# A two-layer graph attention kernel: layer 0's attention product in plain fp32 instead of three fp32r products

## The chip, the core and the metric

The kernel runs on one core of one Trainium2 chip. The metric is the device time of one execution in microseconds (us), the median of several runs.

## The reference, cut to what matters

32 graphs of 256 nodes with 256 features each go through two attention layers. Layer 0 has one head and an additive score; layer 1 has eight heads.

```python
# layer 0, per graph
feat_proj = feats @ W_fc + b_fc
logits = (feat_proj @ w_q + b_q) + swap(feat_proj @ w_k + b_k)
masked = logits + (1.0 - adj_mat) * NEG_BIG
masked = where(masked >= 0, masked, 0.01 * masked)
atten = softmax(masked)
x1 = atten @ feat_proj + feats              # the product that the change touches
# layer 1, per graph and head
scores = Q @ K.T / sqrt(32) + a[:, None] + c[None, :] + b_g + log(adj + 1e-9)
out = softmax(scores) @ V + x1
```

## The kernel before

Everything is held transposed where it helps: x1T is [features, nodes], two tiles of 128 partitions. A tensor that goes into an exact product is split into a high part rounded to fp32r and a low part, the rest. `split_product` (line 759) then runs three fp32r matmuls per 128 of the contraction: high x high, high x low, low x high. Layer 0's projection (`project0`), the keys, queries and values of layer 1 and layer 0's attention product (`combine0`, line 800) are made in this way. The scores use stacks that hold the parts along the partitions. The denominators D (line 903) and the weighted values O (line 916) are plain fp32 products, each with 32 stationary columns and 256 moving ones, four of them on the four quadrants of columns. Transposes (lines 787, 797, 847, 872) are fp32 with a 128x128 identity.

For graph k, layer 0 runs so: `project0` writes feat_proj and two extra columns into PSUM tile F; ScalarE copies the high part (`fp_high`, line 448, to fp_hi); VectorE makes the q and k columns (`make_qk`, 613) and the low part (`fp_low`, 620). TensorE spreads the k column over a row (`key_row`, 779), VectorE adds the penalty and finds the largest (`mask`, 625), ScalarE applies the slope and the exponential (`leak`, `exp0`), VectorE and GpSimd normalise (`reciprocal0`, `normalize`, giving p0n), TensorE transposes (`transpose_p0`, 790, into X), ScalarE copies the high part (`p0T_high`, 475, to pT_hi) and VectorE makes the low part (`p0T_low`, 645). `combine0` multiplies, in two groups c = 0 and 1 of the feature tiles, into X; VectorE adds the features (`add_x`, 650), and layer 1 begins with `keys` (809) and `queries`.

The program is a software pipeline over the graphs, unrolled: step k does for each engine a hand-written list of parts of graphs k to k - 6 (`step` in each engine's block). An engine takes its instructions in that order and waits on semaphores. In TensorE's list (line 921), combine0(k - 2, 0) stands behind node_values(k - 3, 1) and before scores_t(k - 5, 2), and combine0(k - 2, 1) behind scores_t(k - 5, 3) and before scores_t(k - 5, 4). In VectorE's list (line 702) p0T_low(k - 2) stands between the second and third `largest` of graph k - 4, and fp_low(k - 1) behind make_qk(k - 1), before largest(k - 4, 6) and mask(k - 1). PSUM tile X serves the key row, the transposes, combine0 and the c and shift rows in turn; tiles are in pairs by k % 2. keys(k, 0) waits for make_qk and fp_low of graph k + 1, since it overwrites F.

Of the kernel before, what the change touches and what calls it, by code (L numbers as in the profile page):

```python
# [5 lines left out]
F32 = mybir.dt.float32  # L6
# [23 lines left out]
def build(nc, xT, adj, adjT, W_fc, b_fc, w_q, b_q, w_k, b_k, W_q, b_q1, W_k, b_k1, W_v, b_v, w_g, b_g, outT):  # L30
    ctx = ExitStack()
    with ctx:
# [3 lines left out]
        def sem(name):  # L36
            return ctx.enter_context(nc.semaphore(name))

        def pair(name, shape, dt=F32):
            return [sb(f"{name}{i}", shape, dt) for i in range(2)]  # L40
# [25 lines left out]
        x_hi, x_lo = pair("x_hi", [P, FT, NODES], F32R), pair("x_lo", [P, FT, NODES], F32R)  # L66
        xb = pair("xb", [P, FT, NODES])
        penalty = pair("penalty", [P, NT, NODES])
        fp_hi, fp_lo = pair("fp_hi", [P, NT, FEAT], F32R), pair("fp_lo", [P, NT, FEAT], F32R)
        qk = pair("qk", [P, NT, 2])  # L70
        masked = pair("masked", [P, NT, NODES])
        top0, top0q, shift0 = pair("top0", [P, NT]), pair("top0q", [P, NT]), pair("shift0", [P, NT])
# [1 line left out]
        p0 = pair("p0", [P, NT, NODES])  # L74
        sum0, rec0 = pair("sum0", [P, NT]), pair("rec0", [P, NT])
        p0n = pair("p0n", [P, NT, NODES])
        pT_hi, pT_lo = pair("pT_hi", [P, NT, NODES], F32R), pair("pT_lo", [P, NT, NODES], F32R)


        x1T = pair("x1T", [P, FT, NODES])  # L80
# [21 lines left out]
        def halves(b):  # L102
            return b.rearrange("p (t n) -> p t n", t=2)
# [14 lines left out]
        stored = [sem(f"out_stored{i}") for i in range(2)]  # L118

        xhi_sb, xlo_sb, xb_sb, penalty_sb = sem("x_hi_ready"), sem("x_lo_ready"), sem("xb_ready"), sem("penalty_ready")  # L120
        fp_ps, qk_sb, fphi_sb, fplo_sb = sem("fp_made"), sem("qk_ready"), sem("fp_hi_ready"), sem("fp_lo_ready")
        krow_ps, masked_sb, top0q_sb, shift0_sb = sem("k_row_made"), sem("masked_ready"), sem("top0q_ready"), sem("shift0_ready")
        leaky_sb, p0_sb, rec0_sb, p0n_sb = sem("leaky_ready"), sem("p0_ready"), sem("rec0_ready"), sem("p0n_ready")
        pT_ps, pThi_sb, pTlo_sb = sem("p0T_made"), sem("p0T_hi_ready"), sem("p0T_lo_ready")
        x1_ps, x1T_sb, x1hi_sb, x1lo_sb, x1b_sb = sem("x1T_made"), sem("x1T_ready"), sem("x1_hi_ready"), sem("x1_lo_ready"), sem("x1b_ready")

        q_ps, qhi_sb, qlo_sb = sem("q_made"), sem("q_hi_ready"), sem("q_lo_ready")
# [294 lines left out]
        def _(act):  # L422
# [22 lines left out]
                    act.wait_ge(fp_ps, count(k - 1))  # L445
                nc.scalar.copy(x_hi[k % 2][:, :, :], x_in[k % 2][:, :, :]).then_inc(xhi_sb, 1)  # L446

            def fp_high(k):
                act.wait_ge(fp_ps, count(k + 1))
                if k >= 2:  # L450
                    act.wait_ge(x1_ps, count(k - 1))
                nc.scalar.copy(fp_hi[k % 2][:, :, :], halves(F[:, :])[:, :, 0:FEAT]).then_inc(fphi_sb, 1)

            def leak(k):
                act.wait_ge(masked_sb, count(k + 1))
# [16 lines left out]
                                              accum_out=sum0[k % 2][:, t:t + 1])  # L472
                op.then_inc(p0_sb, 1)

            def p0T_high(k):
                act.wait_ge(pT_ps, count(k + 1))
                if k >= 2:
                    act.wait_ge(x1_ps, count(k - 1))
                nc.scalar.copy(pT_hi[k % 2][:, :, :], halves(X[:, :])).then_inc(pThi_sb, 1)

            def x1_high(k):
                act.wait_ge(x1T_sb, count(k + 1))
# [61 lines left out]
            def step(k):  # L544
                if k == 0:
                    prepare0()
                if k == 2:
                    prepare1()
                if has(k - 2):
                    shift_0(k - 2)  # L550
                    exp0(k - 2)
                if has(k - 3):
                    q_high(k - 3)
                if has(k - 5):
                    copy_shift(k - 5)
                if has(k - 3):
                    k_high(k - 3)
                if has(k - 6):
                    log_d(k - 6)
                    reciprocal_d(k - 6)  # L560
                if has(k - 2):
                    p0T_high(k - 2)
                if has(k - 5):
                    exp(k - 5, 0)
                    exp(k - 5, 1)
                if has(k - 3):
                    copy_v(k - 3)
                if has(k - 5):
                    exp(k - 5, 2)
                    exp(k - 5, 3)  # L570
                if has(k):
                    x_high(k)
                if has(k - 5):
                    exp(k - 5, 4)
                    exp(k - 5, 5)
                if has(k - 2):
                    x1_high(k - 2)
                if has(k - 1):
                    fp_high(k - 1)
                if has(k - 3):  # L580
                    copy_c(k - 3)
                if has(k - 5):
                    exp(k - 5, 6)
                    exp(k - 5, 7)
                if has(k - 1):
                    leak(k - 1)
# [3 lines left out]
        def _(dve):  # L590
# [20 lines left out]
                dve.wait_ge(s_const, CONSTANTS)  # L611

            def make_qk(k):
                dve.wait_ge(fphi_sb, count(k + 1))
                if k >= 2:
                    dve.wait_ge(leaky_sb, count(k - 1))
                nc.vector.tensor_tensor(qk[k % 2][:, :, :], halves(F[:, :])[:, :, FEAT:FEAT + 2], qk_bias[:, :].unsqueeze(1).to_broadcast([P, NT, 2]),
                                        ALU.add).then_inc(qk_sb, 1)

            def fp_low(k):  # L620
                dve.wait_ge(fphi_sb, count(k + 1))
                nc.vector.tensor_tensor(fp_lo[k % 2][:, :, :], halves(F[:, :])[:, :, 0:FEAT], fp_hi[k % 2][:, :, :].bitcast(F32),
                                        ALU.subtract).then_inc(fplo_sb, 1)

            def mask(k):
                dve.wait_ge(krow_ps, count(k + 1))
# [14 lines left out]
            def reciprocal0(k):  # L641
                dve.wait_ge(p0_sb, count(k + 1))
                nc.vector.reciprocal(rec0[k % 2][:, :], sum0[k % 2][:, :]).then_inc(rec0_sb, 1)  # L643

            def p0T_low(k):
                dve.wait_ge(pThi_sb, count(k + 1))
                nc.vector.tensor_tensor(pT_lo[k % 2][:, :, :], halves(X[:, :]), pT_hi[k % 2][:, :, :].bitcast(F32),  # L647
                                        ALU.subtract).then_inc(pTlo_sb, 1)

            def add_x(k):  # L650
                dve.wait_ge(x1_ps, count(k + 1))
# [50 lines left out]
            def step(k):  # L702
                if k == 0:
                    prepare0()
                if k == 2:
                    prepare1()
                if has(k - 2):
                    add_q(k - 2)
                if has(k - 6):
                    weigh(k - 6, 7)  # L710
                if has(k - 2):
                    reciprocal0(k - 2)
                if has(k - 4):
                    largest(k - 4, 0)
                if has(k - 3):
                    q_low(k - 3)
                    k_low(k - 3)
                if has(k - 6):
                    divide(k - 6)
                if has(k - 4):  # L720
                    largest(k - 4, 1)
                if has(k - 2):
                    p0T_low(k - 2)
                if has(k - 4):
                    largest(k - 4, 2)
                if has(k - 5):
                    weigh(k - 5, 1)
                if has(k - 4):
                    largest(k - 4, 3)
                if has(k - 3):  # L730
                    copy_ac(k - 3)
                if has(k - 5):
                    weigh(k - 5, 3)
                if has(k - 4):
                    largest(k - 4, 4)
                if has(k - 2):
                    add_x(k - 2)
                if has(k - 4):
                    largest(k - 4, 5)
                if has(k - 5):  # L740
                    weigh(k - 5, 5)
                if has(k - 1):
                    make_qk(k - 1)
                    fp_low(k - 1)
                if has(k - 4):
                    largest(k - 4, 6)
                if has(k - 1):
                    mask(k - 1)
                if has(k - 4):
                    largest(k - 4, 7)  # L750
# [3 lines left out]
        def _(pe):  # L754
# [44 lines left out]

            def combine0(k, c):  # L800
                if c == 0:
                    pe.wait_ge(pTlo_sb, count(k + 1))
                    pe.wait_ge(fplo_sb, count(k + 1))
                op = split_product(halves(X[:, :])[:, c, :], (fp_hi[k % 2], fp_lo[k % 2]), (pT_hi[k % 2], pT_lo[k % 2]),
                                   slice(P * c, P * c + P), slice(0, NODES))
                if c == FT - 1:
                    op.then_inc(x1_ps, 1)

            def keys(k, g):
                if g == 0:  # L810
                    if k == 0:
                        pe.wait_ge(s_wlo, 3)
                    pe.wait_ge(x1lo_sb, count(k + 1))

                    if has(k + 1):
                        pe.wait_ge(qk_sb, count(k + 2))
                        pe.wait_ge(fplo_sb, count(k + 2))
                    else:
                        pe.wait_ge(v_sb, count(k))
                        pe.wait_ge(ac_sb, count(k))  # L820
                op = split_product(halves(F_K)[:, g, :], (wk_hi, wk_lo), (x1_hi[k % 2], x1_lo[k % 2]), slice(P * g, P * g + P), slice(0, NODES))
                if g == GROUPS - 1:
                    op.then_inc(k_ps, 1)
# [199 lines left out]
```

## Time and profile before

| | us |
|---|---|
| median of 3 runs | 590.1 (590.0 to 591.48) |
| the profiled execution | 589.38 |
| its span in the profile | 587.6 |
| PE busy | 537.0 |
| DVE busy | 427.0 |
| ACT busy | 406.4 |
| POOL busy | 460.6 |

The profile shows one execution. PE is TensorE, PEld its weight loads (which overlap its matmuls), DVE VectorE, ACT ScalarE, POOL GpSimd and SP the queue of SyncE. The span lies inside the execution's own time; 1.8 us lie around it. A matmul's duration covers its way through the array, so the durations of matmuls behind one another overlap; the chain of waits counts only what each occupies in order. Idle time of an engine that isn't the bottleneck costs nothing.

### The profile page before, as it was taken

The page shows a single profiled execution, that of the slowest core. Times are in us where ns is not written, and L with a number is a line of the kernel's source. Part 1 is how long each engine was busy: PE and PEld are TensorE (multiplying, and loading weights), DVE is VectorE, ACT ScalarE, POOL GpSimd, SP SyncE. Part 2 cuts the span into 40 slices and gives each one's busy share as a digit, 9 for nine tenths or more (in the row PEclk, how much of TensorE's full clock was granted, in tenths as well). Part 3 has the DMA queues.
Part 4 walks back from the last instruction along what each step waited for, and adds up shares of the span by engine and source line. Part 5 has one row for each costly group of instructions (what it writes and reads, how often), then busy time and mean ns, then how long its engine had stood idle before and what let it go on. Part 6 is the DMA issues. An engine that isn't in the chain of part 4 may idle for free.

```text
span 587.6 us, 15734 instructions
## 1 busy us (share of the span) xinstructions
PE 537.0 (91%) x5312; PEld 450.7 (77%) x5312; DVE 427.0 (73%) x912; ACT 406.4 (69%) x904; POOL 460.6 (78%) x683
## 2 busy tenths in 40 slices
PE   1288899999999999999999999999999999999774
PEld 1176888888888888878888888888888888886442
DVE  1236778887888888878888878878887887886542
ACT  1445767778767877777777778777777777775333
POOL 8235788888889888888888898888887899866445
PEclk9999999999999999999999999999999999999879
DMA  6126657656656666756666665676666666546601
GB/s 170 51 56 173 152 133 183 163 153 171 165 152 166 173 156 166 182 144 171 169 165 161 168 166 151 173 179 171 154 155 165 161 172 155 133 125 147 148 19 36
DMA packets 70335, 87.42 MB, mean 149 GB/s; under 512 B 10480, under 2 KB 45680, under 8 KB 70256
## 3 DMA queue, kind: packets, MB, share of 16 engines
q1 hardware_dynamic: 70256, 86.42, 57.8%
q8 instruction: 43, 0.70, 0.5%
q14 instruction: 36, 0.29, 0.2%
HBM read 26.62 MB, written 8.39 MB: 60 GB/s over the span
## 4 chain that ended last, share of the span: by engine, by line
PE 78%; SPq 6%; POOL 4%; issue 4%; DVE 3%; DMA 3%; ACT 2%; POOLq 0%; DVEq 0%; ACTq 0%
PE F L763 27%; PE S L860 11%; PE T L892 10%; PE O L916 8%; PE D L903 8%; PE X L763 8%; SPq L231 5%; PE X L797 3%; DMA stacks<-shift_rows 2%; DVE top L685 1%; POOL stacks L295 1%; PE X L787 1%; PE X L847 1%; PE X L872 1%; POOL pT L383 1%
## 5 line engine op out<-in xcount | busy, mean ns | idle before, releaser
L685 DVE TENSOR_REDUCE top<-S 128x2 f32<-128x512 f32 x256 | 177.1, 692 | 60.2 <-PE S L860 54.4
L383 POOL TENSOR_TENSOR pT<-pT,wT 128x512 f32<-128x512 f32 x128 | 164.3, 1293 | 7.5 <-ACT pT L531 4.2
L860 PE MATMUL S<-stacks 98*128 98x256 f32 x512 | 113.1, 302 | 3.1 <-DVE top L685 2.8
L531 ACT ACTIVATE T<-T 128x512 f32<-128x512 f32 x128 | 75.1, 587 | 46.3 <-PE T L892 46.2
L892 PE MATMUL T<-stacks 100*128 100x256 f32 x512 | 96.3, 290 | 8.2 <-DMA stacks<-shift_rows 4.0
L531 ACT ACTIVATE pT<-T 128x512 f32<-128x512 f32 x128 | 76.1, 595 | 38.6 <-PE T L892 38.5
L693 DVE TENSOR_TENSOR pT<-T,wT 128x512 f32<-128x512 f32 x128 | 87.9, 687 | 8.8 <-ACT T L531 5.3
L860 PEld LDWEIGHTS S<-stacks 98*128 98x128 f32 x512 | 78.8, 191 | 19.8 <-issue 15.2
L892 PEld LDWEIGHTS T<-stacks 100*128 100x128 f32 x512 | 74.2, 189 | 12.2 <-DVE pT L693 5.6
L903 PE MATMUL D<-pT,ones 128*32 128x256 f32 x1024 | 71.0, 396 | 0.9 <-DVE pT L693 0.9
L916 PE MATMUL O<-pT,V 128*32 128x256 f32 x1024 | 68.9, 387 | 0.0
L388 POOL TENSOR_TENSOR y_out<-y_out,x1b 128x512 f32<-128x512 f32 x32 | 41.2, 1287 | 22.2 <-DVE y_out L700 20.0
L916 PEld LDWEIGHTS O<-pT,V 128*32 128x32 f32 x1024 | 30.7, 111 | 24.3 <-POOL pT L383 6.0
L340 POOL TENSOR_TENSOR x_lo<-x1T,x_hi 128x512 fp32r<-128x512 f32 x32 | 41.0, 1283 | 10.0 <-ACT x_hi L487 9.1
L903 PEld LDWEIGHTS D<-pT,ones 128*32 128x32 f32 x1024 | 30.8, 112 | 23.6 <-issue 2.3
L763 PE MATMUL F<-w_hi,x_hi 128*128 128x258 f32 x128 | 37.3, 291 | 12.2 <-POOL x_lo L304 12.2
L304 POOL TENSOR_TENSOR x_lo<-x_in,x_hi 128x512 fp32r<-128x512 f32 x32 | 40.9, 1279 | 2.1 <-ACT x_hi L446 2.1
L700 DVE TENSOR_TENSOR y_out<-O,recD 128x512 f32<-128x512 f32 x32 | 22.1, 692 | 27.9 <-PE O L916 27.9
L457 ACT ACTIVATE leaky<-masked,qk 128x256 f32<-128x256 f32 x64 | 29.1, 503 | 17.0 <-DVE top L631 17.0
L335 POOL TENSOR_SCALAR p0n<-p,rec 128x256 f32<-128x256 f32 x64 | 30.1, 481 | 13.3 <-DVE rec L643 13.3
L763 PE MATMUL X<-pT_hi,fp_hi 128*128 128x256 f32 x128 | 36.5, 285 | 1.4 <-DVE pT_lo L647 1.4
L368 POOL TENSOR_TENSOR top1a<-top,ac 128x16 f32<-128x16 f32 x32 | 6.9, 217 | 39.3 <-DVE top L685 39.3
(98 smaller groups left out, 1510.7 us busy)
## 6 DMA issues: line engine op xcount, KB each, us to landing
stacks<-parts SPq DMA_DIRECT2D x384, 128.0 KB, 2.4
x_in<-in_x SPq DMA_DIRECT2D x32, 256.0 KB, 3.2
adj_nat<-in_adj SPq DMA_DIRECT2D x32, 256.0 KB, 2.9
adj_tr<-in_adj_T SPq DMA_DIRECT2D x32, 256.0 KB, 3.0
out<-y_out SPq DMA_DIRECT2D x32, 256.0 KB, 2.8
stacks<-c_rows SPq DMA_DIRECT2D x32, 16.0 KB
stacks<-shift_rows SPq DMA_DIRECT2D x32, 16.0 KB
w<-in_L_gnn_W_fc SPq DMA_DIRECT2D x1, 256.0 KB, 2.8
```

The source lines that it names most:

```text
L304: nc.gpsimd.tensor_tensor(x_lo[k % 2][:, :, :], x_in[k % 2][:, :, :], x_hi[k % 2][:, :, :].bitcast(F32), ALU.subtract).then_inc(xlo_sb, 1)
L340: nc.gpsimd.tensor_tensor(x1_lo[k % 2][:, :, :], x1T[k % 2][:, :, :], x1_hi[k % 2][:, :, :].bitcast(F32), ALU.subtract).then_inc(x1lo_sb, 1)
L383: nc.gpsimd.tensor_tensor(pT[:, h, :, :], pT[:, h, :, :], wT[k % 2][:, :, :], ALU.mult).then_inc(pooled_sb, 1)
L388: nc.gpsimd.tensor_tensor(y_out[k % 2][:, :, :], y_out[k % 2][:, :, :], x1b[k % 2][:, :, :], ALU.add).then_inc(yout_sb, 1)
L531: nc.scalar.activation(dst, halves(T[h % 2][:, :]), ACT.Exp).then_inc(e_sb, 1)
L685: nc.vector.tensor_reduce(top1[k % 2][:, :, column:column + 1], halves(S[:, :]), AX.X, ALU.max).then_inc(top1_sb, 1)
L693: nc.vector.tensor_tensor(pT[:, h, :, :], halves(T[h % 2][:, :]), wT[k % 2][:, :, :], ALU.mult).then_inc(vectored_sb, 1)
L763: op = pe.matmul(dst, l[:, c, t0], r[:, c, t1], start=(n == 0), stop=(n == len(terms) - 1))
L860: op = pe.matmul(halves(S[:, :])[:, t, :], stacks[k % 2][0:SHIFT_ROW, 0, r, g, P * t:P * t + P], stacks[k % 2][0:SHIFT_ROW, 1, r, g, :], s ...
L892: op = pe.matmul(halves(T[h % 2][:, :])[:, j, :], stacks[k % 2][0:ROWS, 1, r, g, P * j:P * j + P], stacks[k % 2][0:ROWS, 0, r, g, :], star ...
L903: op = pe.matmul(halves(D[:, :])[HD * r:HD * r + HD, g, :], ones[:, :], pT[:, 4 * g + r, j, :], start=(j == 0), stop=(j == NT - 1), tile_p ...
L916: op = pe.matmul(halves(O[:, :])[HD * r:HD * r + HD, g, :], V[k % 3][:, j, HD * h:HD * h + HD], pT[:, h, j, :], start=(j == 0), stop=(j == ...
```

## The change

fp_hi and fp_lo become one fp32 tile, fp; pT_hi and pT_lo become one fp32 tile, p0T. The two ScalarE copies write these at the places in its list where they wrote the high parts. The two VectorE subtractions are gone. combine0 is, for each of its two groups, two plain fp32 matmuls that accumulate over the node tiles j, where there were six fp32r matmuls. What waited for the low parts waits for the copies. The core of the diff:

```diff
-        fp_hi, fp_lo = pair("fp_hi", [P, NT, FEAT], F32R), pair("fp_lo", [P, NT, FEAT], F32R)
+        fp = pair("fp", [P, NT, FEAT])
...
-        pT_hi, pT_lo = pair("pT_hi", [P, NT, NODES], F32R), pair("pT_lo", [P, NT, NODES], F32R)
+        p0T = pair("p0T", [P, NT, NODES])
...
-            def fp_high(k):
+            def copy_fp(k):
                 act.wait_ge(fp_ps, count(k + 1))
                 if k >= 2:
                     act.wait_ge(x1_ps, count(k - 1))
-                nc.scalar.copy(fp_hi[k % 2][:, :, :], halves(F[:, :])[:, :, 0:FEAT]).then_inc(fphi_sb, 1)
+                nc.scalar.copy(fp[k % 2][:, :, :], halves(F[:, :])[:, :, 0:FEAT]).then_inc(fp_sb, 1)
...
-            def p0T_high(k):
+            def copy_p0T(k):
                 act.wait_ge(pT_ps, count(k + 1))
                 if k >= 2:
                     act.wait_ge(x1_ps, count(k - 1))
-                nc.scalar.copy(pT_hi[k % 2][:, :, :], halves(X[:, :])).then_inc(pThi_sb, 1)
+                nc.scalar.copy(p0T[k % 2][:, :, :], halves(X[:, :])).then_inc(p0T_sb, 1)
...
             def make_qk(k):
-                dve.wait_ge(fphi_sb, count(k + 1))
+                dve.wait_ge(fp_sb, count(k + 1))
...
-            def fp_low(k):
-                dve.wait_ge(fphi_sb, count(k + 1))
-                nc.vector.tensor_tensor(fp_lo[k % 2][:, :, :], halves(F[:, :])[:, :, 0:FEAT], fp_hi[k % 2][:, :, :].bitcast(F32),
-                                        ALU.subtract).then_inc(fplo_sb, 1)
...
-            def p0T_low(k):
-                dve.wait_ge(pThi_sb, count(k + 1))
-                nc.vector.tensor_tensor(pT_lo[k % 2][:, :, :], halves(X[:, :]), pT_hi[k % 2][:, :, :].bitcast(F32),
-                                        ALU.subtract).then_inc(pTlo_sb, 1)
...
-                if has(k - 2):
-                    p0T_low(k - 2)
...
                     make_qk(k - 1)
-                    fp_low(k - 1)
...
             def combine0(k, c):
                 if c == 0:
-                    pe.wait_ge(pTlo_sb, count(k + 1))
-                    pe.wait_ge(fplo_sb, count(k + 1))
-                op = split_product(halves(X[:, :])[:, c, :], (fp_hi[k % 2], fp_lo[k % 2]), (pT_hi[k % 2], pT_lo[k % 2]),
-                                   slice(P * c, P * c + P), slice(0, NODES))
+                    pe.wait_ge(p0T_sb, count(k + 1))
+                    pe.wait_ge(fp_sb, count(k + 1))
+                for j in range(NT):
+                    op = pe.matmul(halves(X[:, :])[:, c, :], fp[k % 2][:, j, P * c:P * c + P], p0T[k % 2][:, j, :], start=(j == 0), stop=(j == NT - 1))
...
                         pe.wait_ge(qk_sb, count(k + 2))
-                        pe.wait_ge(fplo_sb, count(k + 2))
+                        pe.wait_ge(fp_sb, count(k + 2))
```

## Rows read from the trace of the kernel before

**Rows 1.** The page: span, busy us (share) xinstructions, 40 slices of PE and granted clock.
```profile
span 587.6 us, 15734 instructions
...
PE 537.0 (91%) x5312; PEld 450.7 (77%) x5312; DVE 427.0 (73%) x912; ACT 406.4 (69%) x904; POOL 460.6 (78%) x683
...
PE   1288899999999999999999999999999999999774
...
PEclk9999999999999999999999999999999999999879
```

**Rows 2.** By stretches: us; busy us (xcount) of PE, PEld, DVE, ACT, POOL; granted clock, DMA.
```profile
310.18:326.35 16.17, 16.17 (x171) 13.86 (x167) 13.17 (x28) 12.53 (x29) 14.08 (x22) 1.00 0.65 165
64.21:521.98 457.77, 454.50 (x4648) 388.25 (x4648) 368.69 (x785) 350.15 (x783) 393.24 (x587) 1.00 0.64 162
```

**Rows 3.** Waits, 66 to 520 us: waiter <- releaser: us in total, times, longest.
```profile
DVE top L685 <- PE S L860: 40.8, 111, 1.5
...
PE T L892 <- DMA stacks<-shift_rows: 3.1, 4, 1.1
```

**Rows 4.** The chain, 300 to 330 us: start us, us occupied, what xcount.
```profile
303.07 0.43 PE S L860 x2
...
307.05 0.23 PE X L872 x2
307.28 0.24 PE S L860 x2
307.53 1.43 PE D L903 x24
308.96 1.29 PE O L916 x24
310.25 0.58 PE X L797 x4
...
313.24 0.71 PE X L763 x6
...
314.67 0.70 PE X L763 x6
```

**Rows 5.** PE in order of time: the first matmul of a combine0 group.
```profile
313.08 0.27 PE L763 MATMUL X<-pT_hi,fp_hi 128*128 128x256 f32 x1
```

**Rows 6.** The page's costliest groups: out<-in, shapes xcount | busy us, mean ns.
```profile
L903 PE MATMUL D<-pT,ones 128*32 128x256 f32 x1024 | 71.0, 396 | 0.9 <-DVE pT L693 0.9
L916 PE MATMUL O<-pT,V 128*32 128x256 f32 x1024 | 68.9, 387 | 0.0
```

**Rows 7.** Line 916 in two stretches from 308.77 us: durations, first and last start.
```profile
L916 PE MATMUL O<-pT,V x8: 379/379/379, 308.8 to 309.0; 128*32 128x256 f32 x8
...
L916 PE MATMUL O<-pT,V x24: 379/379/379, 308.8 to 309.9; 128*32 128x256 f32 x24
```

**Rows 8.** Weight loads by line and form, 300 to 518 us.
```profile
L903 PEld LDWEIGHTS D<-pT,ones 128*32 128x32 f32 x424 | 12.4, 109 | 8.7
...
L763 PEld LDWEIGHTS X<-pT_hi,fp_hi 128*128 128x128 f32 x52 | 9.8, 188 | 0.0
```

**Rows 9.** The chain in the start, 25 to 39 us.
```profile
27.28 0.70 DVE pT_lo L647
...
28.02 2.93 PE X L763 x12
...
33.57 0.69 DVE fp_lo L622
```

**Rows 10.** PE in order of time in the start, with waits: key_row, then graph 3's transposes.
```profile
33.70 0.43 PE L787 MATMUL X<-ident,qk 128*128 128x128 f32 x2 [0.87 <-DVE qk L617]
...
64.21 0.66 PE L797 MATMUL X<-ident,p0n 128*128 128x128 f32 x4 [1.53 <-POOL p0n L335]
```

**Rows 11.** By stretches, as rows 2: the product of graph 0.
```profile
28.00:31.00 3.00, 2.98 (x14) 2.98 (x15) 0.01 (x1) 0.00 (x0) 0.00 (x0) 1.00 0.55 175
```

**Rows 12.** Weight loads in order of time.
```profile
302.00 0.16 PEld L916 LDWEIGHTS O<-pT,V 128*32 128x32 f32 x8 [0.22 <-POOL pT L383]
```

More of the change, by code:

```diff
@@ L120, in build @@
         xhi_sb, xlo_sb, xb_sb, penalty_sb = sem("x_hi_ready"), sem("x_lo_ready"), sem("xb_ready"), sem("penalty_ready")
-        fp_ps, qk_sb, fphi_sb, fplo_sb = sem("fp_made"), sem("qk_ready"), sem("fp_hi_ready"), sem("fp_lo_ready")
+        fp_ps, qk_sb, fp_sb = sem("fp_made"), sem("qk_ready"), sem("fp_ready")
         krow_ps, masked_sb, top0q_sb, shift0_sb = sem("k_row_made"), sem("masked_ready"), sem("top0q_ready"), sem("shift0_ready")
         leaky_sb, p0_sb, rec0_sb, p0n_sb = sem("leaky_ready"), sem("p0_ready"), sem("rec0_ready"), sem("p0n_ready")
-        pT_ps, pThi_sb, pTlo_sb = sem("p0T_made"), sem("p0T_hi_ready"), sem("p0T_lo_ready")
+        pT_ps, p0T_sb = sem("p0T_made"), sem("p0T_ready")
         x1_ps, x1T_sb, x1hi_sb, x1lo_sb, x1b_sb = sem("x1T_made"), sem("x1T_ready"), sem("x1_hi_ready"), sem("x1_lo_ready"), sem("x1b_ready")
@@ L561, in step @@
                 if has(k - 2):
-                    p0T_high(k - 2)
+                    copy_p0T(k - 2)
                 if has(k - 5):
@@ L578, in step @@
                 if has(k - 1):
-                    fp_high(k - 1)
+                    copy_fp(k - 1)
                 if has(k - 3):
```

## The prediction

> **What bounds the kernel now.** I read the page first. The span is 587.6 us, and TensorE (PE) is busy for 91% of it; its row of slices stands at 9 from the sixth slice to the 37th; VectorE (DVE) is busy for 73% [rows 1]. The reader is to see two regimes: a start in which PE is not full, and a long stretch in which it is. A busy PE is modelled, so the next view is the one by stretches. From the transpose of graph 3's attention (64.21 us) to that of graph 31 (521.98 us) lie 28 steps in 457.77 us, 16.35 us each; PE is busy for 454.50 of them, and a step with no wait lasts 16.17 us with PE busy throughout, DVE for 13.2, ScalarE (ACT) for 12.5 and GpSimd (POOL) for 14.1 [rows 2]. Third, the waits: from 66 to 520 us PE waited 3.1 us for the shift rows' transfer and for no engine, while DVE waited 40.8 us for the scores of PE [rows 3]. So a DVE instruction removed there buys nothing, and a nanosecond of PE work added or removed in a step is one of the step. Last, the chain: it stays on PE through these steps and prices each group by what it occupies in order, without the overlap that is in an instruction's own duration [rows 4]. That is the view the sum is made from.
>
> **The product, before.** combine0 has two groups a graph, each of 6 fp32r matmuls of 128x256. In the chain a group takes 0.71, then 0.70 us, about 0.118 us for a matmul, though each shows a duration of some 0.27 us, since they are pipelined [rows 4, 5]. Per graph: 1.41 us.
>
> **The product, after.** The new group has two matmuls (j = 0, 1) with plain fp32 on both sides. The trace has no such matmul on the full 128x128 array, but it has plain fp32 products with the same 256 moving columns: the denominators and the weighted values. The source issues 512 of each, and the page counts 1024: each plain fp32 matmul is two records [rows 6]. Their x4 come side by side, because four of them use 32 columns of the array each: the first eight start from 308.8 to 309.0 and all 24 from 308.8 to 309.9, five rounds on [rows 7]. So 24 records are 6 rounds, and the chain gives those of O 1.29 us [rows 4]: 0.215 us a round. A round is one record long for each of the four, and a record's own duration (387 against 270 ns) is longer by more than 100 ns too, as pipelined records of twice the streaming would show [rows 5, 6]. I take 0.215 us for a record on the full array as well, since the four quadrants stream together and a single one has no less to stream. Per graph: 2 groups x 2 matmuls x 2 records x 0.215 = 1.72 us. The change costs 1.72 - 1.41 = 0.31 us of PE a graph.
>
> The Trainium skill (FP8 and Floating Point Precision, TensorE Precision Notes) puts a true fp32 product at four passes through the array, which by fp32r's pace would be 4 x 4 x 0.118 = 1.89 us a graph, an estimate. The measured round is a little below four fp32r matmuls, so the row decides.
>
> **Weight loads.** Each record has its own load. The loads of 128 columns in fp32r take 188 ns, those of 32 columns in fp32 109 ns [rows 8]. The 96 further columns cost 79 ns, 0.82 ns each, so a load of 128 columns occupies about 105 ns. It lies under the 215 ns of the record before it, as 105 ns now lie under 118. Price zero; uncovered, 0.105 us a record (a rival, below). Between a group of combine0 and its neighbours the format changes from fp32r to fp32 and back. The nearest rows lie on both sides: around transposes, which are fp32 on the full array, nothing is lost (two in 0.23 us and the two scores behind them in 0.24); around the 32-column products the first group is longer (24 records of D in 1.43 against 1.29 us for those of O behind it) and so are the scores after them (0.43 against 0.24 us) [rows 4]. I take zero: transposes behind O also lose (0.58 us for 4, against 0.23 us for two elsewhere), and there the format doesn't change, so the loss belongs to the change of quadrants [rows 4]. The bound above is 0.14 + 0.19 = 0.33 us a group.
>
> **What is removed.** p0T_low and fp_low, one each a graph, 0.70 and 0.69 us of DVE where the chain passes through them [rows 9]. In the full steps that is 1.4 us of work taken from an engine that waits for PE: worth zero. DVE is what hides them there; if it were the bound they would be worth 1.36 us. The ACT copies stay with the same shapes. combine0 now waits for the ACT copies alone, and no engine is among those that PE waited for in these steps [rows 3]. The product's second group and everything behind it in PE's order (scores_t, scores, projections) come 0.15 us and 0.31 us later in the step; nobody but PE sets their pace. No DMA is added or moved.
>
> **The start.** In the first steps the removed instructions are on the chain: p0T_low 0.70 us in front of graph 0's product, and fp_low 0.69 us in front of keys, at 33.57 us [rows 9] and, by the same order of work, in the two steps behind. What is late next? keys stands behind key_row in PE's order: key_row's two transposes start at 33.70 [rows 10] and two transposes occupy 0.23 us [rows 4], while fp_low ends at 34.26 [rows 9], so each fp_low is worth up to 0.5 us; but graph 1's transposes, which lead the next step, came off the other branch (mask, exp, p0n), which gains about 0.1 us. The product of graph 0 itself is slow there: 12 matmuls occupy 2.93 us [rows 9], 0.24 us each or twice that of a full step, though the row of that stretch gives a granted clock of 1.00 [rows 11]. 8 fp32 records at twice 0.215 are 3.4 us, which eats most of the 0.70. Bounds for the three starting steps together: -2.0 and +1.0 us. I take -0.5, because graphs 1 and 2 pay 0.31 each and gain 0.3 to 0.5 each.
>
> **Sum.** Full steps hold the products of graphs 3 to 31: 29 x 0.31 = 9.0 us. With the start: +8.5 us. The profiled execution took 589.4 us (span 587.6), which becomes 597.9; the median of the runs shown is 590.1, and it becomes 598.6 us. After graph 31's product nothing of the change is left, so the end, where two slices show a granted clock of 7 and 8 tenths [rows 1], should be the same but for a shift of a microsecond either way.
>
> **Rivals.**
> The forecast: 598.6 us, chance 0.82.
> A full-array fp32 record streams at the pace of every other full-array record, 0.118 us; the 0.215 us belong to four quadrants sharing the array. Then a graph's product is 8 x 0.118 = 0.94 us, 0.47 us less than now; 29 x 0.47 = 13.6, with the start 14.1 us less: 576.0 us. It decides from a record shorter than 1.41 / 8 = 0.176 us. For it: no plain fp32 product on the full array is in the trace, and fp32 transposes there take 0.12 us each [rows 4]. Against: the durations of D and O are near each other (396 and 387 ns), though one loads a constant and the other data [rows 6], and the transposes have half as many columns. Chance 0.05. The Trainium skill (Perfetto Trace Analysis, Engine Utilization) gives plain fp32 half the array's output rate; taken for the whole product that would be 4 x 2 x 0.118 = 0.94 us a graph, the same as this rival.
> Change of format costs as much as a change of quadrants: 0.33 x 58 groups = 19.1 us more, 617.7 us. For it: I can't separate the two with a product on the full array. Chance 0.07.
> Loads uncovered: 8 x 0.105 x 29 = 24.4 us more, 623.0 us. Against: for the first eight records of O behind 302 us all eight loads are over in 0.16 us, less than one round [rows 12]. Chance 0.02.
> DVE's relief counts: all waits of PE from graph 3 on vanish (3.1, and 1.5 for p0n at 64.21) [rows 3, 10] and the start gains its 2.0: 590.1 + 9.0 - 4.6 - 2.0 = 592.5 us. Against: the 3.1 us are a transfer, whose chain (last scores, POOL, PE, ACT, queue) doesn't pass through the removed instructions. With a record 0.004 us shorter (8 x 0.004 x 29 = 0.9 us) it would end inside what can't be told from no change. Chance 0.04, 0.03 of it there.
>
> **Range and chances.** The bounds of the small terms give 598.6 - 1.5 (start) - 3.1 (transfer waits) = 594.0 and, with half of one side of the change of format (0.1 us for each of 58 groups, 5.8) and the start's upper end (1.5), 605.9. Left out are the fast record (0.05), most of the relief (0.04), and the two dear cases (0.09), 0.18 in all. A measurement of this kernel tells 0.3%, 1.8 us, from no change: faster 0.05, same 0.03, slower 0.92.
>
> **What would show it.** The page should count 256 matmul records for combine0's line where 384 stood, each with a duration near 380 ns; in the chain a group should take 0.86 us; an undisturbed step 16.48 us; DVE busy 11.8 us a step; and PE's waits unchanged. A step of 15.7 us makes the fast record right, 17.1 the format's price, 17.3 the loads. The prediction is wrong if a step is not longer, whatever the cause.

## The result and the profile after

The changed kernel takes 599.8 us (median of 4, 599.57 to 600.23) and the kernel before 590.8 us (median of 4): a ratio of 1.0146, with a 95% interval of 1.0113 to 1.0179. It is slower by 9.0 us. (A fourth execution, 593.3 us, has raised the median before from the 590.1 us that the forecast starts from.) The profiled execution took 599.9 us with a span of 598.1 us, against 589.4 and 587.6. The profiled one of before is on the fast side: in the comparisons below, the medians of the kernel before are 591.4 to 592.3 us.

The page of the changed kernel answers to [rows 1] and [rows 6]; the last line is the new product:

```profile
span 598.1 us, 15414 instructions
...
PE 550.8 (92%) x5184; PEld 455.3 (76%) x5184; DVE 392.8 (66%) x848; ACT 408.0 (68%) x904; POOL 459.2 (77%) x683
...
PE   1388899999999999999999999999999999998775
...
PEclk9689999999999999999999999999999999999877
...
L890 PE MATMUL D<-pT,ones 128*32 128x256 f32 x1024 | 73.1, 405 | 0.5 <-DVE pT L683 0.5
L903 PE MATMUL O<-pT,V 128*32 128x256 f32 x1024 | 69.6, 390 | 0.0
L792 PE MATMUL X<-p0T,fp 128*128 128x256 f32 x256 | 67.2, 387 | 0.7 <-ACT p0T L479 0.7
```

The reader is to see that VectorE lost 34 us of work, and that PE, with 128 records fewer, gained 14. The product is 256 records of 387 ns on the full array, near the 390 and 405 ns that O and D have on quadrants. The chain of waits of the changed kernel (start, us occupied, what) answers to [rows 4]:

```profile
310.94 1.43 PE D L890 x24
312.37 1.29 PE O L903 x24
313.66 0.59 PE X L784 x4
...
315.93 0.72 PE F L750 x6
316.65 0.86 PE X L792 x4
317.52 0.24 PE T L879 x2
```

A group of the product occupies 0.86 us where it occupied 0.71 and 0.70; the six matmuls before it and the two behind it take what they took. The view by stretches answers to [rows 2]: a step without a wait, and the 28 steps from graph 3's transposes to graph 31's:

```profile
330.28:346.74 16.46, 16.46 (x167) 13.95 (x163) 12.07 (x26) 12.57 (x29) 14.05 (x22) 1.00 0.65 164
64.32:528.92 464.60, 462.93 (x4536) 390.93 (x4537) 337.90 (x729) 351.73 (x783) 392.13 (x587) 1.00 0.63 160
```

And the waits of PE from 66 to 530 us answer to [rows 3]; no engine is among them:

```profile
PE T L879 <- DMA stacks<-shift_rows: 1.3, 2, 0.6
PE S L847 <- DMA stacks<-parts: 0.3, 1, 0.3
```

The 10.5 us between the two spans divide so. The start, up to graph 3's transposes, ends at 64.32 instead of 64.21: 0.1. The 28 steps take 464.60 instead of 457.77: 6.8, which is 28 x 0.29 = 8.1 less 1.3, because the irregular part, what the 28 steps take beyond 28 undisturbed ones (of 16.17 us before and 16.46 after), is 3.7 us instead of 5.0 (the waits listed above are 1.6 of it, and 3.1 before). The end, behind graph 31's transposes, takes 598.1 - 528.9 = 69.2 instead of 587.6 - 522.0 = 65.6: 3.6, of which graph 31's product explains 0.3. So an undisturbed step does what was forecast, and 3.3 us at the end are something that the forecast doesn't have. These are two single executions; whether those 3.3 us belong to the change is asked below.

### The profile page after: what moved, and what is told of

It is laid out like the page before. It is cut to its first block, busy times and chain, and to the rows that moved or that the text cites. A ratio compares the mean times of both kernels' runs of the same rounds, so it can differ in the third digit from the quotient of the medians.

```text
span 598.1 us, 15414 instructions
## 1 busy us (share of the span) xinstructions
PE 550.8 (92%) x5184; PEld 455.3 (76%) x5184; DVE 392.8 (66%) x848; ACT 408.0 (68%) x904; POOL 459.2 (77%) x683
## 4 chain that ended last, share of the span: by engine, by line
PE 79%; SPq 5%; issue 4%; DMA 3%; DVE 3%; POOL 3%; ACT 2%; POOLq 0%; DVEq 0%; ACTq 0%
PE F L750 26%; PE S L847 11%; PE T L879 10%; PE X L792 9%; PE D L890 9%; PE O L903 8%; SPq L231 4%; PE X L784 3%; DMA stacks<-shift_rows 2%; PE X L774 1%; PE X L834 1%; DVE top L675 1%; PE X L859 1%; DMA row_wk<-in_L_gnn_w_k 1%; POOL pT L383 1%
## 5 line engine op out<-in xcount | busy, mean ns | idle before, releaser
L879 PE MATMUL T<-stacks 100*128 100x256 f32 x512 | 107.6, 313 | 6.0 <-DVE pT L683 3.2
L879 PEld LDWEIGHTS T<-stacks 100*128 100x128 f32 x512 | 79.1, 191 | 13.0 <-DVE pT L683 5.6
L890 PE MATMUL D<-pT,ones 128*32 128x256 f32 x1024 | 73.1, 405 | 0.5 <-DVE pT L683 0.5
L792 PE MATMUL X<-p0T,fp 128*128 128x256 f32 x256 | 67.2, 387 | 0.7 <-ACT p0T L479 0.7
L750 PE MATMUL F<-w_hi,x_hi 128*128 128x258 f32 x128 | 38.1, 297 | 12.3 <-POOL x_lo L304 12.3
L792 PEld LDWEIGHTS X<-p0T,fp 128*128 128x128 f32 x256 | 45.0, 193 | 5.0 <-ACT p0T L479 1.1
```

Of the source, the lines that this page charges most:

```text
L750: op = pe.matmul(dst, l[:, c, t0], r[:, c, t1], start=(n == 0), stop=(n == len(terms) - 1))
L792: op = pe.matmul(halves(X[:, :])[:, c, :], fp[k % 2][:, j, P * c:P * c + P], p0T[k % 2][:, j, :], start=(j == 0), stop=(j == NT - 1))
L879: op = pe.matmul(halves(T[h % 2][:, :])[:, j, :], stacks[k % 2][0:ROWS, 1, r, g, P * j:P * j + P], stacks[k % 2][0:ROWS, 0, r, g, :], star ...
L890: op = pe.matmul(halves(D[:, :])[HD * r:HD * r + HD, g, :], ones[:, :], pT[:, 4 * g + r, j, :], start=(j == 0), stop=(j == NT - 1), tile_p ...
```

## The experiments

The questions were three. Does PE alone set the step, so that the removed subtractions are worth nothing? Is the price that of each group by itself, and what would a smaller product or a change of quadrants give? And what made the end longer?

**The two edits apart: lows_gone and lows_kept.** The first takes the subtractions out of the kernel before and leaves it 12 fp32r matmuls, which read the high parts in place of the low ones (the low parts' share of x1T is left out):

```diff
-                if has(k - 2):
-                    p0T_low(k - 2)
...
-                    fp_low(k - 1)
...
-                op = split_product(halves(X[:, :])[:, c, :], (fp_hi[k % 2], fp_lo[k % 2]), (pT_hi[k % 2], pT_lo[k % 2]),
+                op = split_product(halves(X[:, :])[:, c, :], (fp_hi[k % 2], fp_hi[k % 2]), (pT_hi[k % 2], pT_hi[k % 2]),
```

> The kernel before with the two VectorE subtractions taken out; layer 0's attention product still has 12 fp32r matmuls a graph, which read the high parts where they read the low ones (the low parts' share of x1T is left out). My theory (TensorE alone sets the step, VectorE's work is hidden in the full steps): a step stays 16.17 us and the time is that of before, 590.8, within 1.5 us. Rival (VectorE's relief is worth something): 2 to 5 us faster, 586 to 588.5.

The second puts them back into the changed kernel, with PE waiting for them:

```diff
+                if has(k - 2):
+                    p0T_low(k - 2)
...
+                    fp_low(k - 1)
...
-                    pe.wait_ge(p0T_sb, count(k + 1))
-                    pe.wait_ge(fp_sb, count(k + 1))
+                    pe.wait_ge(pTlo_sb, count(k + 1))
+                    pe.wait_ge(fplo_sb, count(k + 1))
```

> The changed kernel with the two subtractions on VectorE still made, at their old places and with TensorE waiting for them as before; nothing reads what they write. My theory: a step stays 16.46 us and the time is that of the changed kernel, 599.8, with 0 to 1.5 us more for the start. Rival: 2 to 5 us slower, 602 to 605.

lows_gone took 590.3 us beside 592.3 of before, a ratio of 0.9968 (0.9945 to 0.9991); lows_kept took 598.3 us, 1.0112 (1.0075 to 1.0148). By stretches, a step of lows_gone and then one of lows_kept:

```profile
292.28:308.46 16.18, 16.18 (x171) 13.86 (x167) 11.97 (x26) 12.53 (x29) 14.13 (x22) 1.00 0.64 167
```

```profile
296.09:312.56 16.47, 16.47 (x167) 13.94 (x163) 13.25 (x28) 12.57 (x29) 14.10 (x22) 1.00 0.67 163
```

Taking 1.2 us from VectorE leaves the step at 16.17 to 16.18, and giving them back leaves it at 16.47: an undisturbed step follows PE's records alone. The first kernel gained 1.9 us by the ratio, 0.4 more than the 1.5 that my theory allowed, and its interval, 0.5 to 3.3 us, reaches into the rival's 2 to 5. The second took 1.5 us less than the 599.8 of the changed kernel, where 0 to 1.5 more were expected; the two weren't run side by side. Some of the first gain is the start: graph 3's transposes come at 63.9 us in lows_gone (64.2 before) and at 65.4 in lows_kept (64.3 in the changed kernel). So the subtractions are worth 0.3 to 1.1 us there, and the dearer product costs about as much; but three traces of the changed kernel that differ only at the end (its own and those of filled_end and filled_end_b, below) have the same point at 64.2, 64.3 and 64.7, so half a microsecond of this is chance. The rest of the first kernel's gain lies in the irregular part of the 28 steps, 3.4 us in lows_gone against 5.0 before; but lows_kept, which has the subtractions, has the least of these, 1.5, so VectorE's relief isn't shown to be what shortens it.

**Half of the graphs: half.** The kernel before with

```diff
+                if k % 2 == 0:
+                    for j in range(NT):
+                        op = pe.matmul(halves(X[:, :])[:, c, :], fp_hi[k % 2][:, j, P * c:P * c + P].bitcast(F32), pT_hi[k % 2][:, j, :].bitcast(F32),
+                                       start=(j == 0), stop=(j == NT - 1))
+                else:
```

> The kernel before, with the plain fp32 product in the graphs of even number only (on the rounded high parts, so the low parts' share of x1T is left out there) and the three fp32r products in the others; both subtractions stay. My theory (the cost is that of each group by itself, 0.145 us, nothing for a change of format and nothing for what stands around it): steps of 16.46 and 16.17 us in turn, 14 or 15 x 0.29 = 4.2 us over before, 595 us give or take 2. Rival (the longer step comes from something that the whole kernel does another way, such as the missing subtractions or a shifted wait): both kinds of step alike, and the time at one of the two ends.

Measured: 595.1 us beside 591.4, a ratio of 1.0077 (1.0050 to 1.0104), about half of the whole change's. The steps come in turn; the stretches of half:

```profile
278.81:295.28 16.47, 16.47 (x166) 13.96 (x162) 13.26 (x28) 12.56 (x29) 14.07 (x22) 1.00 0.65 163
295.28:311.44 16.16, 16.16 (x170) 13.85 (x166) 13.16 (x28) 12.51 (x29) 14.04 (x22) 1.00 0.65 166
```

The price belongs to each graph's product by itself, 0.31 us here. What a change of format adds can't be told from this run, since the fp32 product has the same fp32r neighbours as in the changed kernel; there the chain shows nothing for it, a group at 4 x 0.215 = 0.86 us with unchanged pieces around it.

**A smaller product: one_fp32r and two_fp32r.** On lows_gone, one fp32r product in place of three:

```diff
-                op = split_product(halves(X[:, :])[:, c, :], (fp_hi[k % 2], fp_hi[k % 2]), (pT_hi[k % 2], pT_hi[k % 2]),
-                                   slice(P * c, P * c + P), slice(0, NODES))
+                for j in range(NT):
+                    op = pe.matmul(halves(X[:, :])[:, c, :], fp_hi[k % 2][:, j, P * c:P * c + P], pT_hi[k % 2][:, j, :], start=(j == 0), stop=(j == NT - 1))
```

> As lows_gone, but the product is a single fp32r product, 4 matmuls a graph (all low parts are left out of x1T). My theory (every TensorE nanosecond counts): 8 matmuls of 0.118 us less, 0.94 us a step, so 15.23 us a step and 29 x 0.94 = 27 us off before, about 563 us. Rival (GpSimd with 14.1 us a step or the shift rows' transfer takes over soon): a step of 15.6 or more and 572 us or more.

Measured: 577.8 us beside 592.3, a ratio of 0.9772 (0.9728 to 0.9815). That is 14.5 us off, not 27; the step is 15.81 us, not 15.23. PE's list shows no wait for an engine, yet the pieces of its chain have grown:

```profile
303.05 0.62 PE T L879 x4
...
304.64 0.23 PE X L792 x2
304.87 0.24 PE T L879 x2
305.11 0.38 PE S L847 x2
305.49 0.35 PE T L879 x2
305.84 0.24 PE X L792 x2
306.08 0.24 PE T L879 x2
306.32 0.45 PE S L847 x2
```

The scores and transposed scores that take 0.24 us for two elsewhere take 0.38, 0.35 and 0.45 around the short groups, and four take 0.62 against 0.48. The likely reason is that ScalarE's exponentials and VectorE's work per head have to free a PSUM tile for the next just here, and that the product's groups were the cover; no run shows it. The time falls in the rival's range, but its causes aren't there: PE waited 0.5 us for the shift rows' transfer in all, and for GpSimd not at all. To see whether that is a floor, the same with two products (8 matmuls; the loop over n runs to 2 * NT with j = n // 2):

> As lows_gone, with two fp32r products, 8 matmuls a graph (the low parts are left out, the high ones counted twice). If a step follows TensorE's work down to the floor that one_fp32r met at 15.81 us: 16.17 - 0.47 = 15.70, so the floor holds and the step is 15.8 us, 576 to 579 us. Rival (no floor, but half of what is taken off comes back as waits behind the shorter groups): the midpoint between lows_gone and one_fp32r, 15.99 us, about 583 us.

Measured: 578.5 us beside 592.2, a ratio of 0.9779 (0.9751 to 0.9806), with a step of 15.82 us: the same as with half the product, and as expected. In its chain the scores between the groups show the same growth, smaller:

```profile
307.54 0.47 PE X L793 x4
308.01 0.24 PE T L880 x2
308.25 0.36 PE S L848 x2
308.61 0.24 PE T L880 x2
308.85 0.47 PE X L793 x4
```

So PE's price of a nanosecond for a nanosecond holds upward, and downward only for 0.35 us of a step; below 15.8 us this order of work has a floor. Which of the per-head steps forms it I didn't test by itself.

**One block of quadrants: one_block_before.** The kernel before with the first quarter of O and D moved into the next step's block:

```diff
-                if has(k - 5):
-                    weigh_values(k - 5, 0, 0)
-                    denominators(k - 5, 0, 0)
...
+                    denominators(k - 6, 0, 0)
                     denominators(k - 6, 0, 1)
...
+                    weigh_values(k - 6, 0, 0)
                     weigh_values(k - 6, 0, 1)
```

> The kernel before with the 16 records for the first quarter of the values and denominators of a graph moved from the end of one step to the block of the same kind in the next, so that TensorE goes once a step from products on the full array to products on four quadrants and back, not twice. If a change of quadrants costs what the rows show (0.14 us in, 0.19 us out) and nothing else comes late: 0.33 us less a step, 15.84 us, and 27 to 28 steps x 0.33 = 9 us off before, about 581.5 us. Rival (these losses are waits for the product's data, which move along): no change of the step, 590.8 us; or the block's end, 0.43 us later, delays the division and the exponentials and the time is longer than before.

Measured: 605.0 us beside 592.3, a ratio of 1.0224 (1.0192 to 1.0255), with a step of 16.72 us. Its chain:

```profile
307.15 0.36 ACT c_rows L514
307.51 0.14 issue
307.65 0.41 PE X L787 x2
...
308.29 0.84 PE F L763 x6
309.13 0.23 PE S L860 x2
...
311.98 1.86 PE D L903 x32
313.84 1.73 PE O L916 x32
```

The block is 1.86 + 1.73 = 3.59 us where the two blocks were 1.43 + 1.29 + 0.57 + 0.43 = 3.72, and the scores that followed the removed block in 0.43 us no longer do: the 0.32 us were saved. But that block was the cover for the c row: PE writes it, ScalarE copies it, and only then may key_row reuse the tile. Now PE waits for the copy (12.3 us in 27 steps by its list of waits), and the step is 0.55 us longer. So the loss at a change of quadrants is real, and a late consequence outweighs it. The time is longer, as the second rival had it, but not by its way, a late division and exponentials; neither expectation named the c row.

**An attempt to keep both: reordered_one.** one_fp32r with that single block, the c row ahead of the projection's second half, and the last scores behind key_row and the keys' first half (on VectorE two `largest` also stand later):

```diff
-                    scores_t(k - 5, 6)
-                if has(k - 4):
-                    scores(k - 4, 5)
+                if has(k - 3):
+                    c_row(k - 3)
                 if has(k - 1):
                     project0(k - 1, 1)
-                if has(k - 3):
-                    c_row(k - 3)
...
+                if has(k - 5):
+                    scores_t(k - 5, 7)
                 if has(k - 1):
                     key_row(k - 1)
...
                     keys(k - 2, 0)
                 if has(k - 4):
+                    scores(k - 4, 6)
```

> As one_fp32r (a single fp32r product, the low parts' share left out), with one block of the products on four quadrants a step, and the c row moved ahead of the projection's second half, key_row and the keys' halves and the last scores moved so that the copy of the c row is covered by the projection; on VectorE the q and k columns and the mask come ahead of one largest each. If the loss of one_block_before was the wait for the c row's copy alone: the 0.32 us of the second change of quadrants are kept, a step of 15.4 to 15.6 us and 566 to 570 us. Rival (with this little work on TensorE another wait takes over, ScalarE's exponentials and the largest per head): a step of 15.8 us or more, 577 us or more.

Measured: 640.0 us beside 591.4, a ratio of 1.0837 (1.0796 to 1.0878), a step of 17.83 us. Its list of waits, in total, times and longest:

```profile
PE X L834 <- DVE x1T L646: 19.5, 25, 0.8
PE X L859 <- POOL shift_parts L377: 13.9, 25, 0.6
PE X L774 <- ACT c_rows L514: 7.6, 25, 0.3
```

Three new waits in each of 25 steps: the c row now comes before VectorE has emptied the tile, the last scores come so late that the shift of the next stage isn't ready, and key_row still waits. The theory is out. The time lies in the rival's range, which had no upper end, but these waits aren't the ones that it names; the floor can't be judged from it.

**The end: filled_end, filled_before, filled_end_b, filled_one.** In the last steps PE pauses for the chains of the last graphs. filled_end is the changed kernel with idle matmuls into PSUM tile F, ahead of these pauses. Two waits make sure that F is free. The test `k >= BATCH + 3` and the graphs that are left make it two steps, those of graphs 30 and 31, with 30 idle matmuls each:

```diff
+            def fill(k, n):
+                if k >= BATCH + 3:
+                    for _ in range(n):
+                        pe.matmul(F[:, 0:NODES], w0_hi[:, 0, 0:P], w0_hi[:, 1, 0:NODES], start=True, stop=True)
...
+                if k == BATCH + 3:
+                    pe.wait_ge(v_sb, BATCH)
+                    pe.wait_ge(ac_sb, BATCH)
...
                 if has(k - 5):
+                    fill(k, 12)
                     shift_row(k - 5)
...
+                    fill(k, 3)
                     scores_t(k - 5, 2)
```

> The changed kernel with idle fp32r matmuls into a free PSUM tile in the last four steps, ahead of places where TensorE waits: 12 ahead of each shift row, 3 ahead of each later group of transposed scores. Theory (the end of the changed kernel is 3 us longer because the granted clock fell to half in five stretches of it, where before it fell in three, and it falls because TensorE pauses): fewer such stretches, the end 3 to 6 us shorter, 594 to 597 us. Rival (the clock there doesn't depend on these pauses, or they aren't idle time but the chain): no gain, or up to 3 us slower, 600 to 603.

It took 593.2 us beside 591.4 of before, a ratio of 1.0039 (1.0016 to 1.0063), where the changed kernel has 1.0146: the theory's 594 to 597 us and a little more. The stretches of the changed kernel's end (the number behind POOL's is the granted clock, 0.50 being 1.2 and 1.00 being 2.4 GHz):

```profile
550.00:560.00 10.00, 6.80 (x46) 3.83 (x48) 4.92 (x8) 3.14 (x7) 5.24 (x10) 0.76 0.48 117
560.00:570.00 10.00, 8.00 (x71) 5.12 (x64) 4.89 (x8) 4.30 (x8) 5.37 (x6) 0.84 0.47 124
570.00:580.00 10.00, 7.48 (x67) 3.40 (x70) 3.27 (x5) 2.33 (x5) 3.28 (x7) 0.71 0.01 3
580.00:590.00 10.00, 7.19 (x60) 3.69 (x56) 3.46 (x5) 5.07 (x9) 6.24 (x5) 0.80 0.08 27
```

and those of filled_end:

```profile
550.00:560.00 10.00, 8.77 (x96) 5.83 (x96) 5.02 (x9) 3.60 (x7) 4.45 (x10) 1.00 0.61 148
560.00:570.00 10.00, 8.13 (x66) 6.73 (x67) 6.46 (x11) 4.62 (x8) 7.28 (x7) 1.00 0.36 95
570.00:580.00 10.00, 8.56 (x89) 6.18 (x88) 3.14 (x5) 4.76 (x9) 5.75 (x9) 1.00 0.09 29
580.00:590.00 10.00, 4.97 (x72) 2.71 (x70) 2.08 (x3) 2.67 (x5) 3.26 (x3) 0.98 0.08 28
```

More instructions on PE, and an earlier finish: behind graph 31's transposes (528.4 us) it takes 62.3 us, against 69.2. The three following were run to see how much of the change's cost is left when the end is filled in both, and whether the gain adds.

> The kernel before with the idle matmuls in the last four steps that filled_end has. Theory (the end is slow in every version since the granted clock falls there, and filling holds it up): no stretch at half clock before the last matmuls, 5 to 6 us off before, so 0.990 to 0.992 of it. Rival (only the changed kernel had a bad end): 0 to 2 us off.

> filled_end once more, beside filled_before on the same chip. Theory (the change costs 0.29 us in each of 29 full steps and the start nothing net, whatever the end does): 8.4 to 9 us over filled_before, a ratio between the two of 1.014 to 1.016. Rival (a part of what was measured is the luck of the clock at the end): 5 to 6 us over it.

> one_fp32r with the same filled end (the low parts' share of x1T left out). Theory: the two gains add, 14.5 us for the single product and 5 to 6 us for the end: 0.967 to 0.969 of before, 572 us, faster than either kernel. Rival (the end of this version has another phase and gains nothing): 577 us.

filled_before took 586.6 us, a ratio to before of 0.9919 (0.9892 to 0.9946); filled_end_b 593.7, 1.0031 (1.0006 to 1.0055); filled_one 574.9, 0.9726 (0.9696 to 0.9756). The whole end, from graph 31's transposes on, in the kernel before, the changed one, filled_before and filled_end_b:

```profile
522.00:587.60 65.60, 48.40 (x444) 32.48 (x440) 32.10 (x52) 28.16 (x54) 35.73 (x47) 0.92 0.35 89
```

```profile
528.90:598.10 69.20, 52.84 (x440) 33.84 (x436) 31.61 (x51) 28.17 (x54) 35.53 (x47) 0.84 0.33 84
```

```profile
522.60:586.10 63.50, 53.07 (x504) 39.70 (x500) 32.20 (x52) 28.53 (x54) 35.75 (x47) 0.94 0.36 92
```

```profile
528.50:592.00 63.50, 52.08 (x500) 39.27 (x496) 31.69 (x51) 28.53 (x54) 35.80 (x47) 0.97 0.36 92
```

The end is 63.5 us in both filled kernels, so it is the same once it is filled, where it was 65.6 and 69.2. In the other traces without filling (reordered_one aside) it lies anywhere from 64.9 to 69.0 us, with a granted clock of 0.83 to 0.90: 69.0 in lows_kept, but also 68.6 in one_block_before and 67.4 in two_fp32r, whose product is in fp32r. And filling takes 5.6 us from the kernel before by the medians, where its profiled end had only 2.1 to lose: that execution's end was likely a fast one. So the 3.3 us are not shown to belong to the change; single executions of the end differ by as much.

The ratio of the two filled kernels is 1.0031 / 0.9919 = 1.0113, 6.6 us (7.1 by the medians). That is under the theory's 8.4 to 9 and over the rival's 5 to 6, with intervals too wide to tell them apart, and less than the 9.0 measured without filling. Their traces say where some of it goes: the 28 steps take 457.98 us in filled_before and 464.28 in filled_end_b, 6.3 us more and not 28 x 0.29 = 8.1. As in the first pair (6.8), the undisturbed step is dearer by the full price and the irregular part is smaller, 3.4 us instead of 5.2. filled_one gains 2.8 us on one_fp32r by the medians, which weren't taken side by side, less than the 5 to 6 expected. With its end filled and a single fp32r product (the low parts' share left out) it is faster than either kernel. Without leaving anything out, filled_before is.

## Why the prediction was right, point by point

- **The bound.** PE sets the undisturbed step: lows_gone and lows_kept move VectorE's work by 1.2 us a step and the step by 0.01.
- **The product, after.** Predicted: 256 records near 380 ns and 0.86 us a group; the profile has 256, a mean of 387 ns, and 0.86. The choice that carried the forecast, taking the round of four quadrants for one record on the full array, holds. The Trainium skill (FP8 and Floating Point Precision, TensorE Precision Notes) has a true fp32 product make four passes through the array; the trace agrees nearly, with 0.43 us for a matmul against 0.118 for one in fp32r, a factor of 3.6. The halved output rate that the Trainium skill (Perfetto Trace Analysis, Engine Utilization) gives for FP32_LOW_HIGH, a name which it doesn't explain, fits a record nearly, 0.215 against 0.118, and not the whole product.
- **The step.** Predicted 16.48, measured 16.46: 0.29 more than before instead of 0.31. The chain's groups do differ by 0.31 us, and 0.02 I can't place. Times 29 it is 8.4 us, not 9.0. Nor does a step pay it each time: the sum took every nanosecond of PE work as one of the step, and in two pairs of traces the 28 steps grew by 6.8 and 6.3 us, not by 8.7, because the irregular part shrank by 1.3 and 1.8. Why it shrank, no run shows. VectorE is busy for 12.07 us a step, where I had 11.8: the two subtractions are 1.2 us there, not 1.4.
- **Weight loads and format.** Both at nothing, as taken: a group is four records of 0.215 us, the pieces around the product are unchanged in the chain, and the step is 16.46 us where these rivals have 17.1 and 17.3. The rivals at 617.7 and 623.0 us are out, as is the fast record at 576.0.
- **The start.** Predicted -0.5, found +0.1 in the two profiles. The term that was mis-sized is graph 0's product: I had 3.4 us for 8 records at the low clock against 2.93 for 12 matmuls, and it took 3.79. The traces of one program differ by 0.5 us at that point, so the rest of the 0.6 can't be placed.
- **VectorE's relief.** The transfer waits fell from 3.1 to 1.3 us, and they lie between none and 3.8 in the other versions. They are highest in the kernel before and filled_before (3.1 and 3.8) and at most 2.1 elsewhere, but as low in lows_kept, with the subtractions (0.6), as in lows_gone, without them (1.6), so it isn't the relief. That rival (592.5 us) is out: with the relief alone the kernel gains 0.3% (0.1 to 0.6%).
- **The end.** I took it as unchanged but for a microsecond. In the two profiles it was 3.3 us longer, beyond the product itself. The granted clock there was 0.84 against 0.92, and in the two filled kernels, at 0.97 and 0.94, the ends are equal. The kernel before probably has such slow ends too, to go by the 5.6 us that filling takes from it, so I can't say that the change makes the end longer.
- **Luck in the number.** In the profiled executions the 10.5 us are the forecast 8.5, less 0.6 for cheaper steps and 1.3 for the smaller irregular part, plus 0.6 at the start and 3.3 at the end. The medians, 599.8 us against 598.6 predicted, come that close because these errors partly cancel. By their ratios the filled pair gives 6.6 us for the change, and so does lows_kept, which still has the subtractions. The cost so lies somewhere from 6.6 to 9.0 us, and 8.5 is inside the interval of each of the three. The mechanism, PE paying for each record, is what the runs bear out.

## What to carry to other kernels

Price a matmul by what its group occupies in the chain, not by its duration, and count its records: a plain fp32 product on 256 columns here is two records of 0.215 us, three fp32r products are three of 0.118, so the split is cheaper for TensorE and the work that it costs VectorE is free as long as TensorE is the bound. Before moving a block in a hand-written order, ask which copy of another engine runs beside it: the block that cost 0.32 us in changes of quadrants covered 0.87 (0.32 saved, and the step still 0.55 longer). When a version differs in its steps by what was forecast and in its end by more, compare the granted clock there before looking for a wait, and look at further executions before giving the difference to the change.

## What was not expected

In the start, 12 matmuls of the kernel before stood 0.21 us apart though its row gives a granted clock of 1.00 [rows 11]. In the changed kernel the rows of the same stretch give 0.50, with the product's records 0.43 us apart:

```profile
25.00:28.00 3.00, 1.99 (x6) 1.50 (x7) 0.00 (x0) 1.10 (x2) 1.83 (x4) 0.50 0.00 0
28.00:31.00 3.00, 3.00 (x9) 2.34 (x9) 0.06 (x1) 0.00 (x0) 0.00 (x0) 0.50 0.54 175
```

and its chain there:

```profile
27.12 3.79 PE X L792 x8
```

Both were at 1.2 GHz after PE's long wait, and the first profile lacks the clock's record there. filled_end_b shows that a row can be so: it is the same program up to the end, its eight records occupy 3.74 us at this place, as slow as above, and its row gives 1.00:

```profile
28.00:31.00 3.00, 3.00 (x9) 2.34 (x8) 0.00 (x0) 0.15 (x1) 0.00 (x0) 1.00 0.57 175
```

So the spacing of the matmuls is the surer witness, and a mean clock that includes the start can be too high. And idle matmuls, worth nothing to the result, made the kernel before faster by 0.8% (0.54 to 1.08%). In the changed kernel they raised the granted clock of the end from 0.84 to 0.97 and 0.99; that this is also how they help the kernel before is likely, but the one pair of its traces has 0.92 and 0.94.
